# Mean-free weights, centred residual rows, and the layer norms of a selective scan moved to ScalarE and GpSimd

## What was changed

- `centre` is the identity less 1/128. Used in place of the identity when the output weights (Mamba, feed-forward, last linear layer with its low-rank part) are transposed or added up, it takes the mean over the outputs out of them. WO and the bias of the last layer are centred by VectorE (`centre_rows`), once, at step 3 of attention unit 1. Sublayer outputs then have mean zero in every row.
- GpSimd subtracts each row's mean from x during attention, so that x stays centred; the mean is added back as a bias in the last normalisation.
- `post_norm` (norms 1 and 3) becomes one fused multiply-add per tile instead of a normalisation per tile and an addition per chunk.
- In the scan, `finish_chunk` is gone from VectorE. ScalarE squares the tiles and sums them by `accum_out`, takes ln and exp, and normalises; GpSimd multiplies y with the gate and adds to x. Behind the scan VectorE keeps the last gate and the last two additions.
- `out_projection` takes half 0 of the channels for all tiles first, then half 1, each as soon as its y is gated; it is issued at pair 4 instead of 3, and the other steps move by a pair or two.

The core of the diff; left out are declarations of semaphores, renumbered waits on `consts`, and the same replacement of `ident` by `centre` for the feed-forward and the last linear weights.

```diff
@@ -121,6 +121,9 @@
         ident_b = sb("ident_b", [P, P], BF16)
+        centre = sb("centre", [P, P])
+        w_stats, w_mean = sb("w_stats", [P, 2, 6]), sb("w_mean", [P, 2, 2])
+        squares = sb("squares", [P, 3 * TILES])
         ones = sb("ones", [P, P])
...
@@ -356,8 +362,8 @@
-        Y_AT, YOUT_AT, STATS5, RSTD5_AT, NORM5, RSTD6_AT, NORM6 = 2, 3, 4, 5, 6, 7, 8
-        XT3_AT, TAKE3_AT, FIN_AT, STATS7, RSTD7_AT, NORM7 = 9, 10, 11, 12, 13, 14
+        Y_AT, YOUT_AT, SQUARE5, NORM5, ADD5, SQUARE6, NORM6 = 2, 4, 4, 5, 5, 7, 8
+        XT3_AT, TAKE3_AT, FIN_AT, SQUARE7, NORM7, ADD7 = 9, 9, 10, 11, 12, 12
         SUM_LAG = 3
...
@@ -467,39 +473,46 @@
             nc.gpsimd.tensor_copy(ident_b[:], ident[:]).then_inc(consts, 1)
+            nc.gpsimd.tensor_scalar(centre[:], ident[:], 1.0 / D, None, ALU.subtract).then_inc(consts, 1)
...
-            for u, (c, _) in enumerate(unit):
+                                            pattern=[[-P, SUBS], [NST, 32]], channel_multiplier=-1), 23)
+            for u, (c, quad) in enumerate(unit):
+                if c and quad == 0:
+                    pool.wait_ge(xn_done[0], CHUNKS)
+                    for c2 in ((0,), (1,), (2, 3))[c - 1]:
+                        for i in range(TPC * c2, TPC * (c2 + 1)):
+                            ins = nc.gpsimd.tensor_scalar(x[:, i, :], x[:, i, :], moments[:, i, 0:1], None, ALU.subtract)
+                        ins.then_inc(x_centred, 1)
                 for j in range(TPC * c, steps[u]):
                     s_ = step_base[u] + j
                     q0 = P * (j - TPC * c)
...
@@ -523,6 +536,16 @@
+            def gate_y(c, hf):
+                now = sz[:, hf, CW * c:CW * (c + 1)]
+                pool.wait_ge(y_clip, 2 * c + hf + 1)
+                nc.gpsimd.tensor_tensor(now, y_b[:, hf, :], now, ALU.mult).then_inc(y_done, 1)
+
+            def add_normed(c, n, done):
+                xs = x[:, TPC * c:TPC * (c + 1), :]
+                pool.wait_ge(nrm_done, n)
+                nc.gpsimd.tensor_tensor(xs, xs, nrm[:, 0, :, :], ALU.add).then_inc(done, 1)
+
             def weigh_states(q):
...
@@ -535,9 +558,18 @@
             for q in range(Q):
+                c, i = divmod(q, PAIRS)
                 if q + 1 < Q:
...
                 weigh_states(q)
+                if c and i == Y_AT:
+                    gate_y(c - 1, 1)
+                if i == Y_AT + PAIRS // HALVES:
+                    gate_y(c, 0)
+                if c and i == ADD5:
+                    add_normed(c - 1, 2 * (c - 1) + 1, x3_done)
+                if c and i == ADD7:
+                    add_normed(c - 1, 2 * (c - 1) + 2, x4_done)
...
@@ -570,7 +602,7 @@
-            pe.wait_ge(consts, 2)
+            pe.wait_ge(consts, 6)
             qkv(0)
...
@@ -591,12 +623,13 @@
             tr(b1[:, 2 * P:2 * P + GROUPS], a_rows[:, :], ident[0:GROUPS, 0:GROUPS])
-            tr(b1[0:UDIM, P:2 * P], u_aux[:, :], ident[:, :]).then_inc(prep_pe, 1)
+            mm(b1[0:UDIM, P:2 * P], u_aux[:, :], centre[:, :], start=True, stop=True).then_inc(prep_pe, 1)
             b2 = slot(2)
...
             for i in range(2):
-                ins = tr(b2[:, 2 * P + P * i:3 * P + P * i], w_out[:, P * i:P * (i + 1)], ident[:, :])
+                ins = mm(b2[:, 2 * P + P * i:3 * P + P * i], w_out[:, P * i:P * (i + 1)], centre[:, :], start=False,
+                         stop=(i == 1), skip_group_check=True)
             ins.then_inc(prep_pe, 1)
...
@@ -741,6 +775,7 @@
                 pe.wait_ge(attn_done, QUADS * (c + 1))
+                pe.wait_ge(w_centred, 1)
                 slot_free("project", c)
...
@@ -922,24 +957,22 @@
             def out_projection(c):
-                pe.wait_ge(y_done, 2 * (c + 1))
                 if c:
-                    pe.wait_ge(x4_done, c)
-                for i in range(TPC):
-                    t1 = CW * c + P * i
-                    for hf in range(HALVES):
+                    pe.wait_ge(nrm_done, 2 * c)
+                for hf in range(HALVES):
+                    pe.wait_ge(y_done, 2 * c + hf + 1)
+                    for i in range(TPC):
+                        t1 = CW * c + P * i
                         ins = mm(tail_ps[:, P * i:P * (i + 1)], sz[:, hf, t1:t1 + P], woutT[:, hf, :],
...
                 pe.wait_ge(xn_done[3], c + 1)
-                pe.wait_ge(x3_done, c + 1)
                 transposed_chunk(3, c, xn, tail_ps)
...
                 pe.wait_ge(xT_done[3], c + 1)
-                pe.wait_ge(x3_done, c + 1)
                 for i in range(TPC):
...
@@ -984,6 +1017,62 @@
+            def square_tiles(k, c, tile_of):
+                for i in range(TPC):
+                    n = TILES * (k - 5) + TPC * c + i
+                    ins = f(nrm[:, 1, i, :], tile_of(i), ACT.Square, accum_out=squares[:, n:n + 1])
+                ins.then_inc(squared[k], 1)
+
+            def tail_tile(i):
+                return tail_ps[:, P * i:P * (i + 1)]
+
+            def square_rstd(k, c):
+                t = TILES * k + TPC * c
+                n = TILES * (k - 5) + TPC * c
+                act.wait_ge(squared[k], c + 1)
+                f(lnvar[:, t:t + TPC], squares[:, n:n + TPC], ACT.Ln, bias=eps_col[:, 0:1],
+                  scale=1.0 / D).then_inc(lnvar_of[k], 1)
+                act.wait_ge(lnvar_of[k], c + 1)
+                f(rstd[:, t:t + TPC], lnvar[:, t:t + TPC], ACT.Exp, scale=-0.5).then_inc(rstd_of[k], 1)
+                act.wait_ge(rstd_of[k], c + 1)
+
+            def finish_on_act(c, i):
+                if i == SQUARE5:
+                    act.wait_ge(yout_ps, c + 1)
+                    square_tiles(5, c, tail_tile)
+                if i == NORM5:
+                    square_rstd(5, c)
+                    if c:
+                        act.wait_ge(x4_done, c)
+                    for t in range(TPC):
+                        r = TILES * 5 + TPC * c + t
+                        ins = f(nrm[:, 0, t, :], tail_tile(t), ACT.Copy, scale=rstd[:, r:r + 1])
+                    ins.then_inc(nrm_done, 1)
+                if i == SQUARE6:
+                    act.wait_ge(x3_done, c + 1)
+                    square_tiles(6, c, lambda t: x[:, TPC * c + t, :])
+                if i == NORM6:
+                    square_rstd(6, c)
+                    if c >= 2:
+                        act.wait_ge(xT_ps[3], c - 1)
+                    for t in range(TPC):
+                        r = TILES * 6 + TPC * c + t
+                        ins = f(xn[:, c % 2, t, :], x[:, TPC * c + t, :], ACT.Copy, scale=rstd[:, r:r + 1])
+                    ins.then_inc(xn_done[3], 1)
+                if i == TAKE3_AT:
+                    take_xT(3, c, tail_ps)
+                if i == SQUARE7:
+                    act.wait_ge(fin_ps, c + 1)
+                    square_tiles(7, c, tail_tile)
+                if i == NORM7:
+                    square_rstd(7, c)
+                    act.wait_ge(x3_done, c + 1)
+                    for t in range(TPC):
+                        r = TILES * 7 + TPC * c + t
+                        ins = f(nrm[:, 0, t, :], tail_tile(t), ACT.Identity, scale=rstd[:, r:r + 1],
+                                bias=moments[:, TPC * c + t, 0:1])
+                    ins.then_inc(nrm_done, 1)
+
             nc.scalar.preload_act_table_set("natural_log_exp_and_others")
...
@@ -1186,20 +1275,12 @@
                     decay(q + 1)
+                if c:
+                    finish_on_act(c - 1, i)
                 if c < CHUNKS - 1:
                     keep_last(q)
-                if c and i == RSTD5_AT:
-                    ln_rstd(5, c - 1)
-                if c and i == RSTD6_AT:
-                    ln_rstd(6, c - 1)
-                if c and i == TAKE3_AT:
-                    take_xT(3, c - 1, tail_ps)
-                if c and i == RSTD7_AT:
-                    ln_rstd(7, c - 1)
-            ln_rstd(5, CHUNKS - 1)
-            ln_rstd(6, CHUNKS - 1)
-            take_xT(3, CHUNKS - 1, tail_ps)
-            ln_rstd(7, CHUNKS - 1)
+            for i in range(SQUARE5, NORM7 + 1):
+                finish_on_act(CHUNKS - 1, i)
...
@@ -1250,9 +1331,12 @@
-                chained(normalised(k, c, tile_of, nrm))
-                xs = x[:, TPC * c:TPC * (c + 1), :]
-                v.tensor_tensor(xs, xs, nrm[:, c % 2, :, :], ALU.add).then_inc(done, 1)
+                t = TILES * k + TPC * c
+                dve.wait_ge(rstd_of[k], c + 1)
+                for i in range(TPC):
+                    xs = x[:, TPC * c + i, :]
+                    ins = v.scalar_tensor_tensor(xs, tile_of(i), rstd[:, t + i:t + i + 1], xs, ALU.mult, ALU.add)
+                ins.then_inc(done, 1)
                 dve.wait_ge(done, c + 1)
...
@@ -1369,14 +1453,27 @@
+                dve.wait_ge(x_centred, min(c, 2) + 1)
                 post_norm(1, c, lambda i: sub[:, TPC * c + i, :], x1_done)
...
-            dve.wait_ge(consts, 14)
+            dve.wait_ge(consts, 15)
             for u in range(FIRST):
...
                 finish_max(u)
+
+
```

(88 more changed lines are left out.)

## The program it belongs to

```python
def _layernorm(x, axis=-1, eps=1e-05):
    m = jnp.mean(x, axis=axis, keepdims=True)
    v = jnp.var(x, axis=axis, keepdims=True)
    return (x - m) / jnp.sqrt(v + eps)

x = x + _layernorm(attention(_layernorm(x)))   # 16 heads of 8, causal, ends in out @ WO
x = x + _layernorm(ffn(_layernorm(x)))         # 128 -> 512, relu squared, ends in r*r @ w_proj
x = x + _layernorm(mamba(_layernorm(x)))       # 256 channels x 16 states, scan over 2048 rows
x = x + _layernorm(linear(_layernorm(x)))      # 128 -> 128 with bias
# mamba's end:
#   h = clip(deltaA * h + deltaB_u, -20, 20)   for each of 2048 rows
#   y = einsum('bldn,bln->bld', hs, Cmat)
#   y = clip(y + xc * D_param, -50, 50) * silu(z)
#   return einsum('bld,ed->ble', y, W_out)
```

## Where the time went without the edit

| | before |
|---|---|
| runs, us | 980.79, 983.35, 985.22 (median 983.35) |
| profiled execution, us | 983.37 |
| its span, us | 981.8 |
| VectorE busy, us (share of the span) | 774.1 (79%) |
| TensorE matmul busy | 731.7 (75%) |
| ScalarE busy | 500.5 (51%) |
| GpSimd busy | 313.1 (32%) |
| scan, 653 to 951 us: VectorE / GpSimd / TensorE / ScalarE busy | 280.9 / 215.1 / 169.2 / 89.3 |
| behind the scan, 951 to 982 us: VectorE busy, granted clock | 10.9, 0.50 |

### Its profile

How to read it: one execution, slowest core, us unless ns; L and a number is a source line. 1 busy time by engine, 2 the same in 40 slices (tenths; PEclk the granted TensorE clock), 3 DMA queues, 4 the chain that set the end, 5 groups by cost and what they waited for, 6 DMA issues and landing times.

```text
span 981.8 us, 16156 instructions
## 1 busy us (share of the span) xinstructions
PE 731.7 (75%) x5993; PEld 284.0 (29%) x5993; DVE 774.1 (79%) x1195; ACT 500.5 (51%) x1062; POOL 313.1 (32%) x300
## 2 busy tenths in 40 slices
PE   0777888889999989999888999846654655654553
PEld 0443333333233332333235454311111211211112
DVE  7487887898998989998406356579999899899963
ACT  1522566677787878889773554623322323232210
POOL 9101211110110010010023100049875677676640
PEclk9955889999998999999799999957777767677765
DMA  4350222002000000000000000000000000000000
GB/s 107 70 120 7 61 40 65 3 2 34 2 2 2 2 2 2 1 2 2 2 2 1 1 1 1 0 0 1 1 1 1 0 12 0 1 12 0 1 11 12
DMA packets 19603, 14.35 MB, mean 15 GB/s; under 512 B 3855, under 2 KB 19396, under 8 KB 19524
## 3 DMA queue, kind: packets, MB, share of 16 engines
q1 hardware_dynamic: 19524, 13.31, 6.2%
HBM read 8.91 MB, written 4.19 MB: 13 GB/s over the span
## 4 chain that ended last, share of the span: by engine, by line
PE 44%; DVE 40%; ACT 8%; issue 5%; POOL 1%; DMA 0%; SPq 0%; POOLq 0%; DVEq 0%; ACTq 0%
DVE maxcol L1336 18%; PE bank L715 9%; PE bank L894 8%; DVE arena_v L1552 6%; PE bank L697 5%; DVE arena_v L1488 4%; PE bank L678 3%; PE bank L919 3%; ACT bank L1175 2%; DVE xn L1232 2%; ACT probs L1095 2%; DVE nrm L1232 2%; PE bank L813 1%; DVE x L1255 1%; DVE stats L1220 1%
## 5 line engine op out<-in xcount | busy, mean ns | idle before, releaser
L1336 DVE TENSOR_REDUCE maxcol<-bank 128x2 f32<-128x1024 f32 (+3 forms) x320 | 322.7, 1058 | 47.7 <-PE bank L684 26.4
L1095 ACT ACTIVATE probs<-bank 128x512 f32<-128x512 f32 (+3 forms) x640 | 300.3, 535 | 87.6 <-PE bank L697 81.4
L894 PE MATMUL bank<-arena_k,sel 32*128 32x512 f32 x512 | 107.6, 898 | 124.3 <-DVE arena_v L1488 123.7
L715 PE MATMUL bank<-probs,arena_v 128*32 128x256 f32 (+3 forms) x2560 | 190.5, 377 | 0.5 <-POOL probs L509 0.5
L509 POOL TENSOR_SCALAR_AFFINE_SELECT probs<-probs 128x256 f32<-128x256 f32 x128 | 52.1, 407 | 425.4 <-ACT probs L1095 425.1
L1175 ACT ACTIVATE bank<-bank,neg_ag 128x512 f32<-128x512 f32 x128 | 79.3, 658 | 201.9 <-PE bank L894 201.9
L533 POOL TENSOR_TENSOR arena_v<-arena_v,c_rep 128x1024 f32<-128x1024 f32 x64 | 150.6, 2354 | 55.0 <-DVE arena_v L1552 55.0
L1552 DVE TENSOR_TENSOR_SCAN arena_v<-bank,carry,arena_v 128x512 f32<-128x512 f32 x128 | 156.7, 1265 | 0.0
L697 PE MATMUL bank<-arena_q,arena_k 51*128 51x512 bf16 (+3 forms) x640 | 132.6, 368 | 7.6 <-ACT probs L1095 7.5
L678 PE MATMUL bank<-arena_k,arena_q 48*128 48x512 bf16 (+3 forms) x640 | 122.7, 369 | 16.9 <-DVE maxcol L1336 13.5
L524 POOL TENSOR_SCALAR arena_v<-arena_v 128x1024 f32<-128x1024 f32 x64 | 66.9, 1045 | 114.8 <-DVE arena_v L1488 110.6
(11 more groups left out here) (206 smaller groups left out, 728.0 us busy)
## 6 DMA issues: line engine op xcount, KB each, us to landing
split_parts<-parts SPq DMA_DIRECT2D x8, 384.0 KB, 3.4
arena_q<-split_parts SPq DMA_DIRECT2D x48, 64.0 KB
arena_k<-split_parts SPq DMA_DIRECT2D x48, 64.0 KB
x<-in_L_attn_x SPq DMA_DIRECT2D x4, 256.0 KB, 3.2
arena_q<-maxT SPq DMA_DIRECT2D x64, 3.0 KB
out_x<-x SPq DMA_DIRECT2D x4, 256.0 KB, 2.3
probs<-in_L_ffn_w_fc SPq DMA_DIRECT2D x1, 256.0 KB
probs<-in_L_ffn_w_proj SPq DMA_DIRECT2D x1, 256.0 KB
```

The source lines that it names most:

```text
L715: ins = mm(pv_ps[32 * n:32 * n + 32, lo:hi], vaug[:, j, 4 * quad + n, :], probs[:, s % 3, n, lo:hi], start=(j == 0 and part == 0), stop=(j ...
L894: return mm(dst, sel[rows, sub, :], src[rows, hf, CW * c:CW * (c + 1)], start=True, stop=True, tile_position=(32 * blk, 0))
L1095: f(probs[:, s_ % 3, n, q0:CW], st_bank[(4 * s_ + n) % 3][:, q0:CW], ACT.Exp, scale=DK ** -0.5).then_inc(exp_done, 1)
L1336: v.tensor_reduce(maxcol[:, w_ % 2, i, 2 * m:2 * m + 2, g], job_banks("piece", gp)[:, :, 0:w], AX.X, ALU.max).then_inc(scores_max, 1)
```

## Expected

The prediction took VectorE to bound the scan and summed 983.35 - 32 (scan) - 4 (attention and feed-forward) - 1 (chunk 0) - 2 (behind the scan) = 944 us, with 931 to 960 us in 8 of 10 cases.

## Measured

The edit saved 5.1% of the run time.

| | before | changed |
|---|---|---|
| median, us | 982.39 (980.79 to 985.22, 4 runs) | 932.16 (929.16 to 936.43, 4 runs) |
| ratio, 95% interval | | 0.9489 (0.9443 to 0.9535) |
| profiled execution, its span | 983.37, 981.8 | 933.36, 931.7 |
| up to the first input of the scan | 646.43 | 644.42 |
| scan, first to last input on VectorE | 293.36 | 250.37 |

The three stretches differ by 2.0, 43.0 and 5.1 us, which is the whole difference of the spans, 50.1 us.

What follows compares the result with a forecast made beforehand.

Steps and rivals of the forecast that it cites:

- VectorE bounds the scan, a pair costs 3.7 us, and 15.6 us a chunk leave its list: Scan: VectorE needs 59.1 us for 16 pairs; of 20 us of other work 15.6 us leave, 47 us over three chunks.
- Waits give back 5 us a chunk: Scan: VectorE's waits for GpSimd, TensorE and ScalarE take back 5 us a chunk, 15 in all, leaving 32 us.
- GpSimd's new pieces, priced at half a weighing's length, fill it to 59 of 63.5 us a chunk: Scan: GpSimd's pairs take 54 us a chunk; four new pieces bring it to 59 of 63.5 us.
- ScalarE's batches stand ahead of the next decays: Scan: ScalarE's batches, some 1.5 us, precede the next decays, among the waits put at 5 us a chunk.
- Chunk 0 gives 1 us: Scan, chunk 0: its gate leaving VectorE's list gives 1 us.
- 4 us ahead of the scan: Attention and feed-forward rounds: the fused addition saves VectorE about 1 us a chunk, counted as 4 us after centring WO.
- 2 us behind the scan: Behind the scan: half of the 3.78 us projection runs beside the last y step, 2 us; squares cost about what statistics did.
- The strongest counter-case: Scan: GpSimd, ScalarE and TensorE make VectorE wait over 17 us a chunk, giving 990 us; chance of slower 0.02.

## Looking back

### Why the prediction was right in its direction and range, and where it missed

**The main cause.** The kernel went from 982.39 to 932.16 us, and 43.0 of the 50.1 us between the two traces lie in the scan. VectorE bounds the scan. Of each 79.1 us chunk, 59.1 us were scans and inputs, 17.4 us norms, additions and y steps in the same list, and 2.7 us waits; of the 17.4 us, 14.1 left. With the norms, additions and gates back on VectorE and TensorE's batches on their old pairs, the scan took 293.3 us again instead of 250.4, though the mean-free weights, the fused additions and the split projection stayed. The gain needs both parts: taking the work away while TensorE's batches stay on their old pairs gives 24.4 us of scan (293.3 to 268.9), moving them as well gives the other 18.5. Moving such batches alone, in the kernel before, gives 3.6 us. A batch on TensorE costs little while VectorE's own list is longer than batch plus next spread; once the list is short, it shows. A part of the 18.5 us is the clock: with the old pairs the last linear layer ran at a granted clock of 0.50 and took 5.5 us for 3.3, in each of three chunks. That is 6.6 us, an estimate of this part; why the clock was low there stays open.

**VectorE bounds the scan, a pair costs 3.7 us, and 15.6 us a chunk leave its list.** The bound and the pair held. The 15.6 us were too much: the forecast took all 20 us beside scans and inputs for work, and 2.7 of them were waits. Without its waits the chunk went from 76.5 to 62.4 us, by 14.1 us.

**Waits give back 5 us a chunk.** This is the step that failed. They gave back nothing: VectorE waited 2.7 us a chunk before and 2.6 us after. In the changed kernel 0.6 and 0.5 us are for GpSimd's clip behind its additions, 0.3 us for a spread behind the last linear layer, and the rest for the sums that a y step reads; what had been waits for the projection and the layer, 0.3 and 1.6 us, is gone. The two errors partly cancel: a chunk was forecast to become 10.6 us shorter and became 14.2 us shorter. Over the scan without chunk 0's part that is 40.7 us for a forecast of 32. The batches had been priced with rows from behind the scan, where the granted clock was 0.50: 3.78 us for the projection. The scan of the kernel before had the price that counts: 2.05 to 2.33 us for the projection, and 3.4 us at a clock of 0.93 for the linear layer. In the changed kernel they took 2.05 us at 1.00 and 3.3 us at 0.95. The reasoning was not empty: with projection and linear layer on their old, odd pairs VectorE waited 22.2 us for TensorE's spread in the three chunks, over 7 us each. What it left out is that the change's move by a pair takes each batch away from the summing of states, 1.9 us ahead of the next spread.

**GpSimd's new pieces, priced at half a weighing's length, fill it to 59 of 63.5 us a chunk.** This held: gates and additions took 1.27 us each, half of 2.35 is 1.18, and GpSimd was busy for 59.4 of 64.9 us. It did not become the bound, though 1.1 us a chunk are waits for its clips. With these pieces on VectorE, clear of other waits, the scan grew by 6.5 us.

**ScalarE's batches stand ahead of the next decays.** They did, at 1.1 us for four squares and 1.7 to 2.1 us for a rstd and four normalisations, but VectorE had no wait for a decay in the changed scan.

**Chunk 0 gives 1 us.** It gave 2.3 (from the first input to the y step of chunk 0's second half 75.14 us before, 72.82 now). The gate's 0.69 us left, the clip of y went from 1.25 to 0.70 us, and two waits of 0.46 and 0.55 us were gone.

**4 us ahead of the scan.** The two traces differ by 2.0 us. Over all traces, six with the mean-free weights, the centred rows and the fused additions reach the first input at 642.0 to 645.7 us, mean 643.7, two without at 646.1 and 646.4: 2.6 us, against a scatter of 3.7 us among the six. So this term was about half of what was forecast, and no run isolates it. The fused additions save VectorE 0.7 us a chunk in attention, 1.14 for 1.11 + 0.69 us, and 0.9 us in the feed-forward rounds, 1.13 for 1.36 + 0.69 us. 2.0 to 2.8 us go back in the first four attention units, where the centring of WO stands (1.2 us of VectorE's list); that it is the cause was not tried by itself.

**2 us behind the scan.** 5.1 us came. The half projection beside the last y step gives 2.6 by the trace, and with the projection whole again that end was 2.9 us longer. The forecast had left out that the last normalisation and addition of chunk 2 also leave VectorE's list ahead of the last scan, 1.3 us, and 0.8 us between the last addition and the end of the last store, which no run explains.

**The sum.** Forecast: 32 + 1 + 4 + 2 = 39 us. Traces: 40.7 + 2.3 + 2.0 + 5.1 = 50.1 us. The range reached down to 931 us, and the median lies inside it by 1 us; two of its four runs, 930.97 and 929.16 us, lie outside. That the range held is in part luck. The strongest counter-case, over 17 us of waits a chunk and 990 us, did not come up; by the forecast's own terms 17 us give 980 us, and 990 us would need 20. The old pairs show its mechanism at under half that size.

### What to carry to other kernels

When an engine's in-order list bounds a pipelined loop, take off it what others can do, and then look again at the batches of its neighbours: places that cost 3.6 us of scan under a long list cost 18.5 us under the short one. Price a TensorE batch by rows from the stretch in which it will run: 2.05 us here, where rows from behind the loop gave 3.78. Take the waits out of a list before counting what a change takes off it. Leave a step between a producer and a consumer that stand in each other's way in program order: the same two additions cost 22 us of scan at the pair in which ScalarE makes their input, and 6.5 us one pair later, gates included in both.

### What the runs showed of the hardware

Some of VectorE's instructions stretch where GpSimd works beside them. The addition of 128x512 floats lasts 0.67 to 0.69 us clear of GpSimd's work, and 1.67 to 1.70 us beside a weighing, which itself keeps its 2.34 to 2.38 us; the four tiles of xn took 3.12 us there and 1.11 us behind the scan (timeline of the kernel before):

```profile
744.13 1.67 DVE L1255 TENSOR_TENSOR x<-x,nrm 128x512 f32<-128x512 f32 x1
...
754.21 3.12 DVE L1232 TENSOR_SCALAR xn<-x,moments,rstd 128x128 f32<-128x128 f32 x4
```

By the Trainium skill, page "SBUF — State Buffer", section "Who interferes with whom", VectorE's second pair of SBUF ports is GpSimd's too, and an instruction that needs it waits until the other's whole instruction is over. The trace agrees: the scans, with one input in PSUM, keep their mean of 1.265 us beside GpSimd, while the addition of two SBUF tiles and the normalisation of x out of SBUF stretch.

The start of the kernel shows the same pattern. Eight tiles of the first norm took 15.3 us, the longest single one 7.02 us, beside GpSimd's two memsets of 6.95 us each (timeline of the changed kernel):

```profile
9.66 15.31 DVE L1313 TENSOR_SCALAR xn<-x,moments,rstd 128x128 f32<-128x128 f32 x8
...
10.25 6.95 POOL L493 MEMSET arena_k<- 32x8192 f32 x1
17.25 6.95 POOL L495 MEMSET arena_k<- 32x8192 f32 x1
...
17.49 1.09 PE L582 MATMUL bank<-ident,xn 128*128 128x128 f32 x4 [17.49 <-DVE xn L1313]
```

Where VectorE began by 9.7 us, TensorE's first transposes came at 17.5 us (two traces); where it began at 10.1 us or later they came at 24.0 to 24.5 us (six traces), one memset later. That the memset is the cause was not tried by itself. Little of these 7 us was left at the scan: the changed kernel reached it at 644.4 us, the one with the projection whole, which had begun 7 us later, at 644.2.
